# A routing stage that begins inside the last two turns of the stage before it

## The diff under test

The routing's four engine programs become generators that stop at marked places. In the second routing, the mamba programs advance them at the end of the stage: DVE computes the statistics of groups 0 and 1 ahead of `gate_in` of the last tile (turn 31), and at the end of turn 31, ahead of the last tile's gate, it does the norm, choice, low halves and places of group 0 (and statistics of group 2, norm of group 1). PE and ACT do their parts of group 0, and the transposes of group 1, at the end of turn 31. POOL computes two reciprocal roots (`power_of`) ahead of the last `add_turned`, and the third one and the 8 scatters of group 0 ahead of the last `add_out`. New waits keep apart what shares memory: the norm waits for the last `intra` matmuls, PE waits for ACT's copies out of banks 0 and 1, and the logits of group 1 wait for the last `finish` (`m_x`). The first routing runs through as before.

```diff
 route_dve:
             stats(0)
             stats(1)
+            yield
+            if r:
+                dve.wait_ge(S("m_intra"), NT)
             norm(0)
             for g in range(NG):
...
                 place_rows(g)
+                if g == 0:
+                    yield
 route_act:
                 ratio(g)
+                if g == 0:
+                    yield
 route_pe:
                 ranks(g)
+                if g == 0:
+                    if r:
+                        pe.wait_ge(S("xt"), 2 * g0 + pair(1, 1) + 1)
+                    yield
+                    if r:
+                        pe.wait_ge(S("m_GT"), NT)
+                        pe.wait_ge(S("m_x"), NT)
                 if g + 1 < NG:
                     logits(g + 1)
 route_pool:
             power_of(0)
             power_of(1)
+            yield
...
                 if g + 2 < NG:
                     power_of(g + 2)
                 send(g)
+                if g == 0:
+                    yield
 mamba_dve:
                     conv(i + 1)
+                if i == NT - 1:
+                    next(routing)
                 if inside(i):
                     gate_in(i)
...
                     stepped(i + 1)
+                if i == NT - 1:
+                    next(routing)
 mamba_pool:
                     add_choice(i + 3, 1)
+                if i == NT - 1:
+                    next(routing)
                 if inside(i):
                     add_turned(i)
+                if i == NT:
+                    next(routing)
                 if inside(i - 1):
                     add_out(i - 1)
 mamba_act (end of a turn):
+                if i == NT - 1:
+                    next(routing)
 mamba_pe (end of a turn):
+                if i == NT - 1:
+                    next(routing)
 each engine's program, here DVE:
-            route_dve(dve, 0)
+            for _ in route_dve(dve, 0):
+                pass
             experts_dve(dve, 0)
-            mamba_dve(dve)
-            route_dve(dve, 1)
+            routing = route_dve(dve, 1)
+            mamba_dve(dve, routing)
+            for _ in routing:
+                pass
             experts_dve(dve, 1)
```

More of the change, by code:

```diff
@@ L814, in by_heads, with mamba_dve @@
             return R[:, :].rearrange("p (h t) -> p h t", t=QT)[:, :, g * TG:(g + 1) * TG]
-        def mamba_dve(dve):
+        def mamba_dve(dve, routing):
             dve.wait_ge(S("m_in"), 16 * 6)
@@ L986, in mamba_dve, with mamba_pool @@
                     stepped(i + 1)
-        def mamba_pool(pool):
+                if i == NT - 1:
+                    next(routing)
+        def mamba_pool(pool, routing):
             pool.wait_ge(S("m_in"), 16 * 6)
@@ L1084, in mamba_sync, with mamba_act @@
                     spread(i + 1)
-        def mamba_act(act):
+        def mamba_act(act, routing):
             act.wait_ge(S("m_in"), 16 * 6)
@@ L1246, in mamba_act, with mamba_pe @@
                     turned_b(i + 1)
-        def mamba_pe(pe):
+                if i == NT - 1:
+                    next(routing)
+        def mamba_pe(pe, routing):
             pe.wait_ge(S("m_in"), 16 * 6)
@@ L1450, in _ @@
         def _(act):
-            route_act(act, 0)
+            for _ in route_act(act, 0):
+                pass
             experts_act(act, 0)
-            mamba_act(act)
-            route_act(act, 1)
+            routing = route_act(act, 1)
+            mamba_act(act, routing)
+            for _ in routing:
+                pass
             experts_act(act, 1)
@@ L1459, in _ @@
         def _(pool):
-            route_pool(pool, 0)
+            for _ in route_pool(pool, 0):
+                pass
             experts_store(pool, 0)
-            mamba_pool(pool)
-            route_pool(pool, 1)
+            routing = route_pool(pool, 1)
+            mamba_pool(pool, routing)
+            for _ in routing:
+                pass
             experts_store(pool, 1)
@@ L1476, in _ @@
         def _(pe):
-            route_pe(pe, 0)
+            for _ in route_pe(pe, 0):
+                pass
             experts_pe(pe, 0)
-            mamba_pe(pe)
-            route_pe(pe, 1)
+            routing = route_pe(pe, 1)
+            mamba_pe(pe, routing)
+            for _ in routing:
+                pass
             experts_pe(pe, 1)
```

## The computation

```python
def ffn(x, router_w, w1, w2):            # 8 experts, the best 2 of each token
    logits = jnp.einsum('btd,ed->bte', x, router_w)
    top_vals, top_idx = jax.lax.top_k(logits, K)
    top_w = jax.nn.softmax(top_vals, axis=-1)
    h = jnp.square(jax.nn.relu(jnp.einsum('nd,edh->enh', xf, w1)))
    y = jnp.einsum('enh,ehd->end', h, w2)
    y_sel = y[idx_f, jnp.arange(N)[:, None]]
    return jnp.einsum('nk,nkd->nd', w_f, y_sel)

def mamba(x, ...):
    u = layernorm(x) @ W_in              # z, x, B, C, dt
    xBC = silu(causal_conv(xBC)); dt = softplus(dt + dt_bias)
    h_t = h_{t-1} * exp(dt * A) + dt * x_t B_t ; y_t = h_t C_t   # a scan over tokens
    g = (y + Dp * xs) * silu(z)
    return x + (g * rsqrt(mean(g * g) + EPS) * rms_w) @ W_out

x = x + 0.5 * ffn(layernorm(x), ...)
x = x + mamba(layernorm(x), ...)
x = x + 0.5 * ffn(layernorm(x), ...)
```

## Baseline

| | before |
|---|---|
| median of 3 runs | 1243.62 us (1242.48 to 1245.89) |
| the profiled execution | 1245.17 us, span 1243.4 us |
| PE, DVE, ACT, POOL busy, of the span | 78%, 74%, 56%, 42% |
| last tile's gate on DVE (L954) | starts at 889.74 us |
| 64 scatters of the second routing (L568) | 911.07 us to about 999 us |

### Profiler output for the unedited kernel

How to read it: one execution, slowest core, us unless ns; L and a number is a source line. 1 busy time by engine, 2 the same in 40 slices (tenths; PEclk the granted TensorE clock), 3 DMA queues, 4 the chain that set the end, 5 groups by cost and what they waited for, 6 DMA issues and landing times.

```text
span 1243.4 us, 39924 instructions
## 1 busy us (share of the span) xinstructions
PE 964.6 (78%) x14296; PEld 824.2 (66%) x14296; DVE 917.6 (74%) x2881; ACT 701.8 (56%) x1708; POOL 526.0 (42%) x591
## 2 busy tenths in 40 slices
PE   3442799999568999899898999998565269999960
PEld 3441789898456777677676777776364259999860
DVE  4987466666458998899988999998487636666648
ACT  2332455565357887788787888876222136665530
POOL 2787233333323444444444444443258723333320
PEclk9999999999869999999999999999655579999995
DMA  9556344444335666666666666654312434444549
GB/s 235 183 187 209 77 102 96 101 100 100 107 67 103 116 120 112 114 116 117 117 117 118 116 113 116 118 91 88 58 63 90 133 76 101 103 101 96 100 113 357
DMA packets 193056, 147.49 MB, mean 119 GB/s; under 512 B 112544, under 2 KB 160672, under 8 KB 192736
## 3 DMA queue, kind: packets, MB, share of 16 engines
q0 software_dynamic: 40992, 70.23, 27.1%
q1 hardware_dynamic: 146112, 69.45, 23.5%
q10 hardware_dynamic: 5760, 5.26, 1.3%
HBM read 41.34 MB, written 51.35 MB: 75 GB/s over the span
## 4 chain that ended last, share of the span: by engine, by line
PE 24%; DVE 19%; SPq 18%; issue 14%; ACT 10%; DMA 8%; POOL 7%; DVEq 0%; ACTq 0%; POOLq 0%
SPq L619 10%; DVE cv L886 6%; POOL disp L568 6%; PE bank L683 5%; PE bank L669 5%; PE bank L1257 4%; SPq L621 4%; DVE arena L947 3%; DMA disp<-arena,sloti 3%; ACT cv L1181 2%; PE bank L1326 2%; SPq L602 2%; PE bank L1297 2%; DMA arena<-disp 2%; ACT sq L1159 1%
## 5 line engine op out<-in xcount | busy, mean ns | idle before, releaser
L669 PE MATMUL bank<-arena,weights 128*128 128x128 f16 x3408 | 218.9, 223 | 60.1 <-DMA arena<-disp 59.5
L628 POOL DMA_INDIRECT ychosen<-arena,didx x142 | 138.7, 977 | 270.7 <-DVE didx L734 240.5
L669 PEld LDWEIGHTS bank<-arena,weights 128*128 x3408 | 205.7, 99 | 67.5 <-issue 64.6
L742 DVE TENSOR_TENSOR arena<-arena 128x512 f32<-128x512 f32 x142 | 98.3, 692 | 156.0 <-ACT arena L704 155.8
L683 PE MATMUL bank<-weights,arena 128*128 x1704 | 208.6, 273 | 0.0
L704 ACT ACTIVATE arena<-bank 128x512 f32<-128x512 f32 x142 | 84.8, 597 | 191.6 <-PE bank L669 177.9
L683 PEld LDWEIGHTS bank<-weights,arena 128*128 128x128 f16 x1704 | 160.8, 98 | 16.3
L568 POOL DMA_INDIRECT disp<-arena,sloti x128 | 132.4, 1034 | 59.0 <-issue 34.9
L886 DVE SCALAR_TENSOR_TENSOR cv<-U,vec,cv 128x128 f32<-128x128 f32 x480 | 128.7, 345 | 0.0
L1028 POOL DMA_DIRECT2D yi<-turned_y x32 | 27.8, 868 | 188.0 <-DMA turned_y<-y 188.0
L747 DVE TENSOR_TENSOR arena<-arena 128x512 f16<-128x512 f32 x142 | 98.2, 692 | 5.2 <-DVE arena L742 0.4
(11 more groups left out here) (171 smaller groups left out, 2103.1 us busy)
## 6 DMA issues: line engine op xcount, KB each, us to landing
arena<-in_w SPq DMA_DIRECT2D x16, 512.0 KB, 4.9
yg<-ychosen SPq DMA_DIRECT2D x32, 256.0 KB, 2.8
X<-yg POOLq DMA_DIRECT2D x64, 128.0 KB, 3.9
arena<-dtx SPq DMA_DIRECT2D x128, 64.0 KB, 3.3
yi<-yc POOLq DMA_DIRECT2D x32, 256.0 KB, 4.1
turned_y<-y SPq DMA_DIRECT2D x128, 64.0 KB, 1.8
yi<-turned_y POOLq DMA_DIRECT2D x32, 256.0 KB, 4.1
arena<-ychosen SPq DMA_DIRECT2D x32, 256.0 KB, 5.3
```

The costliest lines, as they stand in the source:

```text
L628: pool.indirect_dma_start(ychosen, bass.IndirectOffsetOnAxis(ap=didx[:, t % NIDX:t % NIDX + 1], axis=0), ysb[t % YB][:, :], None).then_inc ...
L669: mm = pe.matmul(o, chunk(where, 2 * ("hl".index(w) * WN + c * HID + m * P), P), v, start=c == 0 and n_ == 0, stop=c == KD - 1 and n_ == 2)
L742: dve.tensor_tensor(hq[t % 2][:, :], hr[t % 2][:, :], hr[t % 2][:, :], ALU.mult).then_inc(S("hq"), 1)
```

## On the chip

The kernel now needs 1.3% less time.

| | before | after |
|---|---|---|
| median | 1243.72 us (4 runs, 1242.48 to 1245.89) | 1226.74 us (4 runs, 1225.64 to 1230.29) |
| ratio after to before | | 0.9867, 95% interval 0.9842 to 0.9891 |
| span of the profiled execution | 1243.4 us | 1224.5 us |

The kernel is 1.3% faster, 17.0 us by the medians. The forecast was 1230.3 us, 13.3 us less than before.

A forecast was written before the change was run, and what follows sets the result against it. POOL's 64 scatters (88.3 us) were taken to bound the kernel where the change acts. First scatter 14.5 us earlier, less 0.9 us and a 0.3 us gap for the output add: 13.3 us off, 1230.3 us, range 1226 to 1235.

The forecast's parts named there:

- The statement that POOL's scatters bound this part: Routing, first to last scatter: the chain of waits stays on POOL, 88.3 us for 64 scatters, 1.38 us each.
- The norm was forecast behind the last intra matmuls: Group 0's norm on DVE: waits for the last intra matmuls, which end at 881.1 us; before, it came at 898.87 us.
- The gate was to be delayed by about 3 us: Last tile's gate on DVE, after group 0's places: some 3 us later than before, which doesn't matter by itself.
- The forecast's sum: First scatter near 896.5 us, 14.5 us earlier; output add costs 0.9 us and a 0.3 us gap; 13.3 us off.
- From the gate's start to the end of that root: POOL before the first scatter: finishing the last tile's root takes 2.6 us from the gate's start.
- group 2's root: POOL, after the last tile's root and before the first scatter: computing it takes 1.2 us.
- The output add among the scatters: Last tile's output add on POOL, now among the scatters: costs 0.9 us and a gap of 0.3 us.
- the way from the norm to the places: Group 0's routing: places ready 11 to 12 us after the last intra matmuls end, near 892.5 us.
- The loss feared for group 1: Group 1's logits wait for the last projection; places near 909 us, perhaps a microsecond or two lost on POOL.
- the chain by which the kernel could have become slower: Gate, projection, scaling, group 1's logits behind group 0's places: if over 14 us later than taken, POOL idles, about 1247 us.

## Looking back

### Why the prediction was right

The time came out as forecast in direction and nearly in size: 1226.74 us against 1230.3 us forecast, with a range of 1226 to 1235. It was a near thing at the lower end, by 0.7 us, and 1.4 to 2.4 us of the 17.0 us lie in stretches that the forecast did not speak of.

**The main cause.** POOL's 64 scatters, which hold the chain of waits during 88 us, start earlier. Before, they began only after group 0's whole routing, and this began only behind the last tile: DVE and PE waited for the last tile's transfer with nothing to do, and then the norm waited until POOL had issued the last tile's output add and computed the roots. With the change, group 0's norm, logits, choice and places run in that wait, its root is computed early, and its scatters go ahead of the output add. The first scatter starts 25.05 us after the mark (the start of ACT's exponential of the last tile) instead of 40.68, and the last one 14.6 us earlier. This gain has two halves. With the last tile's gate put back ahead of group 0's routing on DVE, and all else as in the change, 7.4 us of the 14.6 were lost and 7.2 stayed: the first half is the work done in the wait, the second POOL's new order with the early statistics and roots. With the early statistics and roots alone 6.0 us stayed and 8.6 were lost. These two kernels took 1236.70 and 1236.94 us, where the changed kernel took 1227.38 and the kernel before 1245.56 us beside them.

**The statement that POOL's scatters bound this part** was right. From the first scatter of group 1 to the last scatter the time was 76.68 us before and 76.48 us after: what happens on the other engines changed nothing there. The Trainium skill, "Perfetto Trace Analysis", section "DMA Instruction — SWDGE (GPSIMD)", says that the profiled end of a DMA issued from GpSimd is when its last descriptor is written, not when the data has moved. The trace agrees: a scatter shows 0.96 us on POOL, while the chain of waits gives the last one 2.47 us until it released the next engine. So the rows on POOL measure issue, and all 64 scatters moved with the first one, but for the 1.2 us of the output add that now stands among them.

**The terms of the sum.** The norm was forecast behind the last intra matmuls, 881.1 us, which is 10.7 us after the mark: measured 11.2 and 10.7 us in two traces. The gate was to be delayed by about 3 us without harm: it came 21.3 us after the mark instead of 19.4, 1.9 us later. It was not quite without harm: POOL's root for the last tile hangs on the gate and stood ahead of the first scatter, which came 3.70 us after the places of group 0 were ready. The forecast's sum had this order in it, with the terms that follow. From the gate's start to the end of that root 2.6 us were forecast and 2.60 us measured (889.98 to 892.58 us), and for group 2's root behind it 1.2 us forecast and 1.00 us measured. The output add among the scatters was to cost 1.2 us: 12.85 - 11.64 = 1.21 us. Moving it ahead of the scatters instead made POOL wait 4.50 us and the last scatter 3.5 to 4.4 us later, so its place behind group 0 is part of the gain.

**The term that was mis-sized** is the way from the norm to the places, taken from the trace of before as 11 to 12 us. From the norm's start to the start of the places' last step it took 11.13 us before (898.87 to 910.00 us), and 9.96 and 9.44 us in the two traces of the change. Before, PE had idled through the wait; after, it went on from the last mamba turn after 0.88 us, and the 8 transposes and 16 logit matmuls took 1.25 and 2.89 us instead of 1.94 and 3.58 us. So the logits were done 5.04 us after the norm's start instead of 6.19, which is 1.15 of the 1.17 us between the first trace and the one of before. The first scatter was forecast 896.5 - 870.39 = 26.1 us after the mark and came after 25.05 and 24.02 us.

**The loss feared for group 1** did not come, and was not in the sum: its places, forecast near 909 us (38.6 us after the mark), were ready at 904.04 us (35.3 us), 0.3 us before POOL had issued group 0's last scatter, and POOL still had the add and a root to do until 906.42 us:

```profile
903.84 0.20 DVE L396 CAST sloti<-slotf 128x8 uint32<-128x8 f32 x1
```

So the chain by which the kernel could have become slower, the gate, the projection, the scaling and then group 1's logits, ran ahead of POOL.

**The rest.** Between the mark and the last scatter the forecast was 13.3 us, and 14.6 and 15.6 us were measured in two traces of the change against one of before. The medians differ by 17.0 us, and by 18.2 us in the runs beside the experiments. What lies beyond the middle part was not pinned down by any edit: it falls in stretches with the same instructions, which varied by 7.0 us (ahead of the last turn) and 4.3 us (after the last scatter) among six traces, and a lasting gain of some 2 us there is not excluded.

### What to carry to other kernels

When one engine's row of issues bounds a stage, look for what sets its first issue, and pull that chain into the nearest wait of the stage before; here two engines waited for a round trip through DRAM, and 10 us of the next stage's first group fitted in. Only the first group has to be early: the later ones hid behind POOL. The early work gave half of the gain and POOL's order the other half, so look also at what stands directly ahead of the first issue in its queue: an add that waits for a projection cost 3.5 to 4.4 us ahead of it and 1.2 us behind. Something stands there still: POOL issued the first scatter 3.70 us after group 0's places were ready, because the last tile's root and the root of group 2 came first. What moving them behind the scatters would give was not tried; the last tile's scaling needs its root, and the logits of group 1 wait for that scaling.

### What the runs showed of the hardware

PE's speed in the first group depended on what it had done before. In the kernel with the last tile's gate put back ahead of group 0's norm on DVE, PE had waited 10.21 us and then took 1.94 us for the transposes and 3.58 us for the logits; in the changed kernel it came from the mamba matmuls with 0.88 us of waiting:

```profile
880.77 1.25 PE L517 MATMUL bank<-cst,arena 128*128 128x128 f32 x8 [0.88 <-issue]
882.09 2.89 PE L528 MATMUL bank<-rw,arena 128*128 128x8 f32 x16
```

The view by stretches gives the granted clock (the column after POOL's busy time, as a share of the full 2.4 GHz; 0.50 is 1.2 GHz) for the changed kernel:

```profile
876.00:882.00 6.00, 4.45 (x144) 3.46 (x144) 5.69 (x24) 2.62 (x5) 2.22 (x3) 1.00 0.06 15
882.00:885.00 3.00, 2.94 (x18) 2.92 (x18) 2.50 (x11) 1.77 (x5) 0.90 (x2) 0.65 0.27 64
885.00:888.00 3.00, 2.20 (x22) 1.80 (x21) 2.57 (x18) 1.29 (x3) 0.91 (x2) 0.50 0.67 110
888.00:897.00 9.00, 5.00 (x18) 3.31 (x14) 5.90 (x23) 1.91 (x5) 4.36 (x6) 0.53 0.11 30
897.00:900.00 3.00, 2.83 (x24) 2.60 (x24) 0.95 (x9) 1.59 (x5) 2.39 (x3) 0.99 0.34 116
```

and for the kernel before:

```profile
882.00:890.00 8.00, 0.00 (x0) 0.00 (x0) 0.26 (x1) 0.13 (x1) 1.78 (x2) 0.59 0.49 82
890.00:900.00 10.00, 5.19 (x14) 3.56 (x15) 5.36 (x24) 1.79 (x4) 3.83 (x5) 0.50 0.10 14
900.00:905.00 5.00, 5.00 (x25) 4.76 (x24) 3.44 (x14) 2.33 (x5) 1.19 (x1) 0.50 0.00 0
```

Before, PE did nothing from 882 to 890 us, the clock fell to the low level, and it stayed there through the transposes and logits of group 0. After, these began at the high level and ended at the low one; and the logits of group 1, at 896.98 us, took 1.92 us at a clock of 0.99, behind a projection of 3.78 us. The Trainium skill, "TensorE: Matmul & The Clock Gate", section "What's actually happening", says that a clock gate is set by how busy PE has been recently, with half the rate as the idle level; these rows agree in the two levels, 0.50 and 1.00, and in the fall after the wait. They don't show what makes the clock rise: before, it stayed at 0.50 from 900 to 905 us, though PE was busy for all of the 5.00 us. The forecast had taken the slow durations from the trace of before for a place where PE came to the work busy.

The other surprise is the scatter between executions of one program on one core: the kernel before spread from 1239.79 to 1248.46 us in 15 runs, and the time up to the last mamba turn from 867.91 to 874.87 us in six traces in which the programs up to there don't differ.
